# Two-part float32r operands on the two row halves of the array, in place of three-part bf16 operands

## The edit

q and k are kept as two parts, the first written as float32r (a float32 that the writing engine rounds for TensorE), the second the rest in float32; the matmuls read both as float32r. The four products of parts take 4 x 8 = 32 rows. Two of the four heads of a step lie on partitions 0 to 63 and two on 64 to 127 (`TILES` = 2), so a score matmul covers 33 rows and an attend matmul 35 rows within one half. The order of units is such that unit n of `attend` and unit n of `scores` are of different halves. A step has 42 units of each kind instead of 39, for the same 72 and 48 matmuls. The two parts of the maxima are made by VectorE (two more small instructions for each half of the queries), and GpSimd's five instructions for three parts are gone; their transposes are float32. The third parts of q and k and one buffer (`y2`) are gone; operand loads are one for each half of the array; the ring of exp results has 14 places instead of 13. The core of the diff:

```diff
-NP3 = 3
-ROWS = NP3 * NP3 * HE
-MROW = 96
+NP = 2
+ROWS = NP * NP * HE
+PAD = ROWS
+MROW = ROWS + 1
+KROWS = MROW + NP
+TILES = 2
+SLOTS = G // TILES
+TROW = P // TILES
-DIAG_GAP = (1, 4)
+DIAG_AT = {1: ((2, 7), (0, 5)), 0: ((1, 3), (0, 2))}
 def score_units():
     units = []
     for half in (1, 0):
+        sides = []
+        for tile in range(TILES):
+            blocks, rest = range(half * 4, half * 4 + 4), []
+            slots = range(tile * SLOTS, (tile + 1) * SLOTS)
+            for i in reversed(blocks):
+                nk, first = i % 4, i - i % 4
+                if nk == 1 or (nk == 2 and half):
+                    rest.append((False, i, tuple(slots), first, nk))
+                elif nk:
+                    rest += [(False, i, (h,), first, nk) for h in slots]
+            for i in reversed(blocks):
+                if i >= 4:
+                    rest += [(False, i, (h,), 0, 4) for h in slots]
+            for at, i in zip(DIAG_AT[half][tile], blocks[::2]):
+                rest.insert(at, (True, i, tuple(slots), i, 1))
+            sides.append(rest)
+        for a, b in zip(*sides):
+            units += [b, a]
     return units
 def attend_units():
...
-            per = 2 if half == 0 and n == P else PT // n
-            units += [(half, kb, tuple(range(h, h + per)), q0, n) for h in range(0, G, per)]
+            per = 2 if n == P or (half and n == 2 * P) else 1
+            for slot in range(0, SLOTS, per):
+                for tile in range(TILES):
+                    first = tile * SLOTS + slot
+                    units.append((half, kb, tuple(range(first, first + per)), q0, n))
-RING = 13
+RING = 14
-        split_dram = nc.dram_tensor("split_dram", (2, H, HE, NP3, NP3, TOK), BF16, kind="Internal").ap()
+        split_dram = nc.dram_tensor("split_dram", (2, H, HE, NP, NP, TOK), F32, kind="Internal").ap()
-        q_op = sb("q_op", [P, 2, G, C], BF16)
-        k_op = sb("k_op", [P, 2, G, C], BF16)
+        q_op = sb("q_op", [P, 2, SLOTS, C])
+        k_op = sb("k_op", [P, 2, SLOTS, C])
             def load_rows(par, half, t):
                 sp.wait_ge(S["rows_copied"], 2 * t + (1 if half else 2))
-                sp.dma_start(q_op[MROW:MROW + NP3, par, :, half * PT:(half + 1) * PT], top_t[:, half, :])\
-                    .then_inc(S["rows_loaded"], 16)
+                for tile in range(TILES):
+                    row = TROW * tile + MROW
+                    sp.dma_start(q_op[row:row + NP, par, :, half * PT:(half + 1) * PT],
+                                 top_t[NP * SLOTS * tile:NP * SLOTS * (tile + 1), half, :])\
+                        .then_inc(S["rows_loaded"], 16)
-                    act.activation(parts(p)[:, side, 0, :], small_bank("qk"[side], p)[:, :], ACT.Identity,
-                                   bias=bqk[:, side:side + 1]).then_inc(S["qk_hi"], 1)
+                    act.activation(parts(p)[:, side, 0, :].bitcast(F32R), small_bank("qk"[side], p)[:, :],
+                                   ACT.Identity, bias=bqk[:, side:side + 1]).then_inc(S["qk_hi"], 1)
             def scores(n, u, par):
...
-                for c, h in enumerate(heads):
-                    mm = pe.matmul(s_ps[:, n % SBANKS, c * w:(c + 1) * w], q_op[0:MROW, par, h, P * i:P * (i + 1)],
-                                   k_op[0:MROW, par, h, P * k0:P * (k0 + nk)], start=True, stop=True)
+                blocks = ((i, k0), (i + 1, k0 + 1)) if is_diag else ((i, k0),)
+                for c, ((q, k), h) in enumerate((b, h) for b in blocks for h in heads):
+                    row, slot = TROW * (h // SLOTS), h % SLOTS
+                    mm = pe.matmul(s_ps[:, n % SBANKS, c * w:(c + 1) * w],
+                                   q_op[row:row + PAD + 1, par, slot, P * q:P * (q + 1)].bitcast(F32R),
+                                   k_op[row:row + PAD + 1, par, slot, P * k:P * (k + nk)].bitcast(F32R),
+                                   start=True, stop=True)
             def attend(n, u, par):
...
                 for c, h in enumerate(heads):
+                    row, slot = TROW * (h // SLOTS), h % SLOTS
                     mm = pe.matmul(st_ps[:, n % STBANKS, c * nq:(c + 1) * nq],
-                                   k_op[:, par, h, P * kb:P * (kb + 1)], q_op[:, par, h, q0:q0 + nq],
+                                   k_op[row:row + KROWS, par, slot, P * kb:P * (kb + 1)].bitcast(F32R),
+                                   q_op[row:row + KROWS, par, slot, q0:q0 + nq].bitcast(F32R),
                                    start=True, stop=True)
             def maxima(half, t):
...
+                hi, low = (top_p[:, half, :, :, c, :] for c in range(NP))
                 dve.tensor_reduce(top[:, half, :, :], tops[:, half, :, :, :], AX.X, ALU.max)\
                     .then_inc(S["top_ready"], 1)
+                dve.tensor_reduce(hi.bitcast(F32R),
+                                  tops[:, half, :, :, :].rearrange("p i (t s) c -> p i t s c", t=TILES), AX.X, ALU.max)\
+                    .then_inc(S["hi_ready"], 1)
+                dve.wait_ge(S["top_ready"], n)
+                dve.wait_ge(S["hi_ready"], n)
+                dve.tensor_tensor(low, top[:, half, :, :].rearrange("p i (t s) -> p i t s", t=TILES), hi, ALU.subtract)\
+                    .then_inc(S["low_ready"], 1)
-            def max_parts(half, t):
...
-                pool.tensor_scalar(top_n[:, half, :, :], top[:, half, :, :], -1.0, None, ALU.mult)\
-                    .then_inc(S["negated"], 1)
-                pool.tensor_scalar(hi, top[:, half, :, :], -1.0, None, ALU.mult).then_inc(S["hi_ready"], 1)
...
-                pool.tensor_tensor(mid, top_n[:, half, :, :], hi, ALU.subtract).then_inc(S["mid_ready"], 1)
-                pool.tensor_tensor(top_r[:, half, :, :], top_n[:, half, :, :], hi, ALU.subtract)\
-                    .then_inc(S["res_ready"], 1)
...
-                pool.tensor_tensor(low, top_r[:, half, :, :], mid, ALU.subtract).then_inc(S["low_ready"], 1)
```

More of the change, by code:

```diff
@@ L32 @@
 F32 = mybir.dt.float32
+F32R = mybir.dt.float32r
 BF16 = mybir.dt.bfloat16
@@ L76, in score_units @@
     for half in (1, 0):
[L77 to L89, removed]
+        sides = []
[14 more added lines that the diff above has]
+            sides.append(rest)
+        assert len(sides[0]) == len(sides[1])
+        for a, b in zip(*sides):
+            units += [b, a]
     return units
@@ L138 @@
 DIAG_AFTER = {min(n + DIAG_DELAY, (HALF1 if n < HALF1 else NSU) - 1): k for k, n in enumerate(DIAG_DONE)}
-LAST_FINISH = {35: ["divide", "times"], 36: ["fill ot"], 37: ["read ot"]}
+LAST_FINISH = {36: ["divide", "times"], 38: ["fill ot"], 39: ["read ot"]}
 LEFT_FINISH = [("divide", 1), ("times", 1), ("fill y", 0), ("read y", 0), ("fill ot", 1), ("read ot", 1), ("add", 0),
                ("fill y", 1), ("read y", 1), ("add", 1)]
-PREPARE = {"norm": 0, "fill xt": 3, "read xt": 4, "fill q": 12, "read q": 13, "mid q": 13, "low q": 15,
-           "fill k": 16, "read k": 19, "mid k": 19, "low k": 21, "split": 23, "scale": 23, "near": 26, "far": 29,
+PREPARE = {"norm": 0, "fill xt": 3, "read xt": 4, "fill q": 12, "read q": 13, "low q": 13,
+           "fill k": 16, "read k": 19, "low k": 19, "split": 23, "scale": 23, "near": 26, "far": 29,
            "rescale": 35, "fill v": NAU + 4, "read v": NAU + 5, "fill vt": NAU + 12, "read vt": NAU + 14,
@@ L156 @@
 AT = {"max 0": 1, "fill out 0": 6, "read out 0": 7, "fill rows 0": 9, "read rows 0": 10, "v": 23,
-      "fill rows 1": 29, "read rows 1": 30, "fill out 1": 32, "read out 1": 33, "weight 0": 7, "weight 1": 34,
-      "parts 0": 1, "parts 1": 26}
+      "fill rows 1": 30, "read rows 1": 31, "fill out 1": 33, "read out 1": 34, "weight 0": 7, "weight 1": 35}
 def step_order(parity):
@@ L188, in step_order @@
                 order.append((half, "WEIGHT", half))
-            if n == AT[f"parts {half}"]:
-                order.append((half, "PARTS", half))
         for step, what, half in ((0, "rows", 0), (1, "rows", 1), (-1, "out", 0), (0, "out", 1)):
@@ L210 @@
 AHEAD = PIECES // B
-SPLIT = 16 * 2 * NP3
+SPLIT = 16 * 2 * NP
 def pieces_for(u):
@@ L253 @@
     for _side in "qk":
-        FIRST += [("PREPARE", f"{_stage} {_side}", _p) for _stage in ("fill", "read", "mid", "low")]
+        FIRST += [("PREPARE", f"{_stage} {_side}", _p) for _stage in ("fill", "read", "low")]
     FIRST.append(("PREPARE", "split", _p))
@@ L348, in program @@
         qk_f = sb("qk_f", [P, 2, PT])
-        qk_r = sb("qk_r", [P, 2, PT])
-        qk_p = sb("qk_p", [P, 2, NP3, PT], BF16)
+        qk_p = sb("qk_p", [P, 2, NP, PT])
         v_p = sb("v_p", [P, PB, D])
@@ L366, in program @@
         e0 = sb("e0", [P, 2, 2, 4, G])
[L367 to L370, removed]
+        top_p = sb("top_p", [P, 2, 4, TILES, NP, SLOTS])
+        top_t = sb("top_t", [NP * G, 2, PT])
         sums_t = sb("sums_t", [P, 2, PT])
@@ L376, in program @@
         y1 = sb("y1", [P, PB, D])
-        y2 = sb("y2", [P, PB, D])
         y3 = sb("y3", [P, PB, D])
@@ L427, in parts @@
```

(98 more changed lines are left out.)

18 lines of the change are left out of this document (6 added, 12 removed).

## The computation

```python
xn  = layernorm(x)
qkv = einsum('bhce,ef->bhcf', xn split into heads, Wqkv) + bqkv
q, k, v = split(qkv)
att = einsum('bhqe,bhke->bhqk', q, k) / sqrt(8)
mask = tril(ones((c, c)), k=-1)
att = softmax(att * mask)            # masked scores are 0, not -inf
s   = (att @ v) heads joined @ Wr + br
g   = silu(fp8_round(xn / input_scale) * input_scale @ (w_fp8 * weight_scale) + bias)
out = x + s * g
```

## The kernel as it stood

| | before |
|---|---|
| time, median of 3 runs (lowest to highest) | 607.96 us (606.85 to 611.6) |
| span of the profiled execution | 609.6 us |
| PE (TensorE matmul) busy | 526.4 us, 86% of the span |
| DVE (VectorE) busy | 478.9 us, 79% |
| ACT (ScalarE) busy | 455.6 us, 75% |
| POOL (GpSimd) busy | 332.4 us, 55% |
| mean granted TensorE clock, as a share of full speed | 0.955 |
| chain that ended last: PE, DVE, issue, ACT, DMA, POOL | 57%, 9%, 9%, 7%, 6%, 6% |

### Its profile

How to read it: one execution, slowest core, us unless ns; L and a number is a source line. 1 busy time by engine, 2 the same in 40 slices (tenths; PEclk the granted TensorE clock), 3 DMA queues, 4 the chain that set the end, 5 groups by cost and what they waited for, 6 DMA issues and landing times.

```text
span 609.6 us, 14922 instructions
## 1 busy us (share of the span) xinstructions
PE 526.4 (86%) x4003; PEld 245.9 (40%) x4065; DVE 478.9 (79%) x856; ACT 455.6 (75%) x949; POOL 332.4 (55%) x692
## 2 busy tenths in 40 slices
PE   0437689999999998988989898998989899989994
PEld 0124343544354434444344343444344434443432
DVE  6579888889889788976889678878889697879513
ACT  0324279888988898776987788877987788787882
POOL 5422449545763676473863658454853646463641
PEclk9957589999999999997999899999999999999998
DMA  5068104211330215021420306002430302030001
GB/s 140 9 182 253 44 3 155 80 41 43 136 100 20 63 65 172 4 60 36 152 82 1 95 1 207 26 17 78 147 86 1 97 2 80 3 97 2 2 5 49
DMA packets 50862, 43.24 MB, mean 71 GB/s; under 512 B 4864, under 2 KB 50816, under 8 KB 50816
## 3 DMA queue, kind: packets, MB, share of 16 engines
q1 hardware_dynamic: 47600, 42.36, 23.2%
q10 hardware_dynamic: 3216, 0.33, 0.4%
HBM read 21.31 MB, written 20.97 MB: 69 GB/s over the span
## 4 chain that ended last, share of the span: by engine, by line
PE 57%; DVE 9%; issue 9%; ACT 7%; DMA 6%; POOL 6%; ACTq 3%; SPq 2%; POOLq 0%; DVEq 0%; another core or an unknown queue 0%
PE pv_ps L822 16%; PE s_ps L789 15%; PE st_ps L803 15%; DVE tops L1019 4%; DMA q_op<-top_t 4%; ACT probs L653 3%; PE mix_ps L719 3%; PE mix_ps L768 3%; PE mix_ps L731 2%; DMA split_dram<-qk_p 1%; ACTq L697 1%; ACTq L702 1%; DVE tops L1028 1%; ACT diag L628 1%; SPq L528 1%
## 5 line engine op out<-in xcount | busy, mean ns | idle before, releaser
L653 ACT ACTIVATE probs<-st_ps 128x512 f32<-128x512 f32 (+2 forms) x624 | 321.8, 569 | 87.1 <-PE st_ps L803 54.7
L1019 DVE TENSOR_REDUCE tops<-s_ps 128x1 f32<-128x512 f32 (+4 forms) x496 | 296.0, 633 | 67.7 <-PE s_ps L789 62.6
L789 PE MATMUL s_ps<-k_op,q_op 96*128 96x128 bf16 (+3 forms) x1152 | 233.9, 282 | 28.2 <-DVE tops L1019 14.7
L803 PE MATMUL st_ps<-q_op,k_op 128*128 128x512 bf16 (+3 forms) x706 | 204.7, 326 | 1.3 <-ACT probs L653 0.6
L1188 POOL TENSOR_SCALAR_AFFINE_SELECT probs<-probs 128x128 f32<-128x128 f32 (+2 forms) x368 | 124.5, 351 | 121.3 <-ACT probs L653 118.1
L822 PE MATMUL pv_ps<-probs,v_op 128*32 128x512 f32 (+3 forms) x1536 | 164.7, 501 | 0.9 <-POOL probs L1188 0.5
L803 PEld LDWEIGHTS st_ps<-q_op,k_op 128*128 128x128 bf16 x768 | 68.3, 98 | 150.2 <-ACT probs L653 101.4
L789 PEld LDWEIGHTS s_ps<-k_op,q_op 96*128 96x128 bf16 x1152 | 100.3, 100 | 63.1 <-DVE tops L1019 24.4
L628 ACT ACTIVATE diag<-s_ps 128x512 f32<-128x512 f32 x128 | 76.7, 599 | 15.1 <-PE s_ps L789 15.1
L1146 POOL TENSOR_SCALAR_AFFINE_SELECT diag<-diag 128x1024 f32<-128x1024 f32 x64 | 70.3, 1098 | 32.2 <-ACT diag L628 30.5
L1028 DVE TENSOR_REDUCE tops<-diag 128x8 f32<-128x1024 f32 x64 | 77.5, 1211 | 5.9 <-POOL diag L1146 5.4
(11 more groups left out here) (113 smaller groups left out, 424.7 us busy)
## 6 DMA issues: line engine op xcount, KB each, us to landing
split_dram<-qk_p SPq DMA_DIRECT2D x36, 384.0 KB, 3.4
q_op<-split_dram SPq DMA_DIRECT2D x32, 288.0 KB
k_op<-split_dram SPq DMA_DIRECT2D x32, 288.0 KB
x_all<-L_attn_x SPq DMA_DIRECT2D x4, 512.0 KB, 8.4
out<-y SPq DMA_DIRECT2D x8, 256.0 KB, 2.4
split_dram<-qk_p SPq DMA_DIRECT2D x6, 288.0 KB, 4.2
split_dram<-probs SPq DMA_DIRECT2D x6, 288.0 KB, 4.0
split_dram<-qk_p SPq DMA_DIRECT2D x6, 96.0 KB, 2.2
```

Source lines behind the costliest of these rows:

```text
L653: act.activation(probs[:, n % RING, 0:w], st_ps[:, n % STBANKS, 0:w], ACT.Exp, scale=SCALE)\
L789: mm = pe.matmul(s_ps[:, n % SBANKS, c * w:(c + 1) * w], q_op[0:MROW, par, h, P * i:P * (i + 1)], k_op[0:MROW, par, h, P * k0:P * (k0 + nk ...
L803: mm = pe.matmul(st_ps[:, n % STBANKS, c * nq:(c + 1) * nq], k_op[:, par, h, P * kb:P * (kb + 1)], q_op[:, par, h, q0:q0 + nq], start=True ...
L1019: dve.tensor_reduce(tops[:, half, i % 4, heads[0]:heads[-1] + 1, slot], s_ps[:, n % SBANKS, 0:len(heads) * nk * P].rearrange("p (h k) -> p ...
```

## Forecast, written ahead of the run

It took TensorE, busy 92 of 100 us, as the loop's pace, then VectorE and ScalarE; 100 us becoming 93 to 95 over roughly 500 us gave 25 to 35 us, so 608 - 26 = 582 us, range 552 to 640.

## Measured

New time over old: 1.299, so slower.

The changed kernel took 816.56 us (median of 4 runs, 790.98 to 839.73) against 608.67 us before (median of 4 runs); the ratio is 1.299 (95% interval 1.288 to 1.310). The ratio rests on the executions at 790.98 and 794.33 us; the other two (838.78 and 839.73) are left out of it, since their granted clock was lower, 0.616 and 0.617 against 0.652 and 0.660. The profiled execution took 790.98 us, its span is 789.2 us.

The account below looks back on a forecast made before the run.

Parts of the forecast that it names:

- the sum: Whole kernel: the loop's gain in TensorE time less added VectorE and ScalarE costs, giving 608 - 26 = 582 us.
- TensorE would then have slack: Loop: cheaper score products free TensorE, busy 92 of 100 us; VectorE and ScalarE at 82 become the next limit.
- If float32r streams as bf16 does and the two halves work side by side, a pair shrinks towards one: Score products: a 512-column pair costing 0.388 and 0.389 us one after the other shrinks towards one of them.
- 100 us become about 93 to 95: Loop: VectorE at some 86 of 100 us plus 7 or 8% hand-off idle shortens each 100 us to 93 to 95.
- 25 to 35: Loop: the gain in us over its roughly 500 us, including a few us from the shorter maxima path.
- The added fixed costs: Exp and reduce: three more units a step, about 6 us each; VectorE's small instructions for 32 maxima, about 13 more.
- The 3 us at the start: Startup: a gain of about 3 us.
- The 26 us that were taken: Whole kernel: the gain subtracted from 608 us to reach the forecast of 582.
- The way to slower: 128-column products: float32r may stream like f32, 768 products at 0.20 us more, half hidden, about 650 us; slower had 0.26.
- The path from the maxima: Maxima back to TensorE: shortens without GpSimd's five instructions; TensorE waits 13.8 us in 200 there, a few us gained.

Follow-up runs that it names:

- whole-array kernel: The changed kernel with every score and attend product over all 128 rows in float32r, so no two run side by side: 661.17 us, 1.088 of before.
- whole-array bf16 kernel: The changed kernel with every score and attend product over all 128 rows, matmuls reading the upper two bytes of each float32 as bf16: 624.79 us, 1.027 of before.

## Review

### Why the prediction was wrong

The forecast was 582 us (552 to 640), most likely faster; measured were 816.56 us as the median, with a ratio of 1.299 to the kernel before; the profiled execution took 791 us.

**The main cause is the clock, a term that the sum did not have.** The step that failed is "TensorE would then have slack": the sum took durations and busy shares from the profile before, at a mean clock of 0.955, and kept them for products of a quarter to a third of the rows. In the changed kernel the mean granted clock is 0.652: most of the loop runs at 1.2 GHz instead of 2.4, although TensorE is busy 98 of 100 us. What brings it down is that score and attend products cover 33 and 35 rows of the array where the old ones covered 96 and 128. With the products padded to 62 and 64 rows in each half, by rows that add zero, the clock went to 0.917 and the time to 649.7 us: 141 us of the loss. In the other direction, the old bf16 kernel with its products cut to 33 and 35 rows fell from 0.955 to 0.556 and took 965.5 us, with TensorE busy 100 of 100 us for 300 us on end. So neither idleness nor float32r nor the halves are needed for it. The Trainium skill, "TensorE: Matmul & The Clock Gate", section "What's actually happening", sets the clock by how busy TensorE has been; where busy is read as the busy time of the profile, these runs differ, and the measurement decides: a fully busy engine stayed at half speed.

**"If float32r streams as bf16 does and the two halves work side by side, a pair shrinks towards one": right in the columns, wrong in the weight loads.** At full clock the two halves start 0.01 us apart, and 512-column pairs follow at 0.24 to 0.34 us. The price of the pair before was misread: 0.388 and 0.389 us "one after the other" are (nearly; 123.8 / 322 is 0.384) durations of products that overlap. In the kernel before they start 0.22 us apart, so a pair cost 0.44 us, and the halves could give back 0.2 of it and not 0.39. And a float32r weight load of 128 columns takes 0.19 to 0.20 us where bf16 takes 0.10, and the sum had no term for it. Reading the same operands as bf16 brought the whole-array kernel from 661.2 to 624.8 us and the padded halves from 649.7 to 616.8: 33 to 36 us. By the traces most of this comes from the 128-column products: four of them hold the next product back for 0.39 us as float32r and 0.23 as bf16, while 512-column products follow at 0.23 with either. The Trainium skill, "TensorE: Matmul & The Clock Gate", section "Weight-path perf modes — Fast Weight Load (FWL) and DoubleRow", says that the fast load is on for 128 weights of a type other than FP32; the traces agree, if float32r is counted with FP32: 196 ns against 99.

**"100 us become about 93 to 95": even where the slack came, the time did not.** This step failed by its size. Between two bf16 kernels at clock 0.964 and 0.946, one with 128-row products and one with halves of 62 and 64 rows, TensorE went from 94 to 87 of 100 us and the time from 624.8 to 616.8, 8 us instead of 25 to 35. TensorE's share of 92 had been read as the limit. VectorE and ScalarE, at 80 to 83 of 100, are close behind, and the gain turned into waits for them: 129 us of waiting before TensorE's weight loads ended with ScalarE's exp (99 with 128-row products) and 61 with VectorE's maxima (41). Each of the two products has three PSUM buffers; whether more of them would turn the waits into time was not tried.

**The added fixed costs were put at 6 us on ScalarE and 6 + 13 on VectorE, inside a gain that stayed at 25 to 35 us.** The whole-array bf16 kernel, which has them all at clock 0.964, is 18 us slower than the kernel before. There ScalarE's busy time rose by 6 us, but VectorE's by 2 only (its two new instructions took 12, other work shrank), and TensorE's by 16, for which the sum had no term. Which part makes the 18 us is open. The 3 us at the start did not come: the first weight load of an attend product begins at 77.5 us in the changed kernel and began at 77.4 before. The 26 us that were taken are the low end of 25 to 35, without these 3.

**The way to slower was the wrong one.** It had a chance of 0.26 and was float32r at the price of f32 in 128-column products, 0.20 us more each. In the whole-array kernels a 128-column score product shows 98.5 / 640 = 0.154 us as float32r and 69.3 / 640 = 0.108 as bf16: 0.05 more. **The path from the maxima** did shorten: over the whole run TensorE waited 18.1 us for that load in the kernel before and 3.4 in the whole-array bf16 kernel, at a like clock. In the changed kernel no such wait appears, but that shows little, since an engine that is late anyway meets a load that has landed.

Put together: 607 + 18 (units, instructions, order) - 8 (halves) + 33 (float32r in place of bf16) + 141 (rows and clock) = 791 us. These are differences between neighbours in one chain of runs, so they add up by construction; the 18 us hold several edits, and the 8 and the 33 hold a small move of the clock (0.964 to 0.946 to 0.917).

### What to carry to other kernels

Before packing a product into fewer rows of the array, ask what the granted clock will do: every duration of the profile before holds only at the clock at which it was taken, and here padding with zero rows, which computes nothing, was worth 141 us. Read the clock row of the page before the busy shares: a TensorE that is busier with the same columns is slower, not better fed. And an engine at 92 of 100 with two others at 80 to 83 and few buffers between them is not a limit whose removal gives back its share; relieving it by 6 of 100 gave 8 us of 625.

### What had not been expected of the hardware

- TensorE busy for 300 us at 100 of 100 and a granted clock of 0.50 throughout, with bf16 products over 33 and 35 rows.
- Rows that hold 0 on one side and -1 on the other are enough to keep the clock up: 0.917 with 62 and 64 rows in each half against 0.652 with 33 and 35.
- In the changed kernel the full-clock stretch from 384 to 413 us made 1.45 attend products a us, the half-clock one that follows 0.91. The clock fell after a slice of 4 us (412 to 416) in which TensorE was busy for 2.99, and then stayed at 0.50 up to 472 us, with TensorE busy 3.4 to 4.0 of every 4 us.
- This recurs: full clock from 125 to 154, 210 to 239, 296 to 325, 384 to 413 and 473 to 502 us, half clock between. In the 4 us before each rise some 3 us went to value products, which cover 128 rows; just before each fall TensorE was busy for only 0.99 to 1.50 of 2 us. Such a gap alone does not do it: in the bf16 kernel with 62 and 64 rows in each half, 34 of 41 slices of 2 us at full clock with TensorE busy for 1.5 us or less (from 100 to 600 us) were followed by 4 us at full clock; in the changed kernel none of six was (100 to 740 us).
- A float32r weight load of 128 columns at 190 to 196 ns over 128 rows and 193 to 201 over 64, so the rows hardly matter to it; bf16 95 to 100 ns, also when it is read with a step of two elements. These are means of kernels with a mean clock of 0.917 and above.
